# Spreading the gate rows of a routed FFN over the partitions: by DMA through a DRAM scratch in place of TensorE products

## The chip, the cores and the metric

The kernel runs on one core of a Trainium2 chip. The metric is the device time of one execution in microseconds (us). The engines are called PE (TensorE), DVE (VectorE), ACT (ScalarE), POOL (GpSimd) and SP (SyncE, which here only issues DMAs).

## What is computed

Four layers work on 512 tokens of width 128: an attention over a graph (L0_gnn), a feed-forward layer with 8 experts of which each token takes one (L0_ffn), a cosine attention (L1_gnn), and a feed-forward layer in which each token takes two of 8 experts (L1_ffn). Each is added to its input. The change is in the last:

```python
def _L1_ffn_ref(x, Wg, bg, W1, b1, W2, b2):
    xf = x.reshape(-1, D)
    gate_logits = xf @ Wg + bg
    top_w, top_i = jax.lax.top_k(gate_logits, TOP_K)
    top_w = jax.nn.softmax(top_w, axis=-1)
    w_dense = jnp.sum(jax.nn.one_hot(top_i, E) * top_w[..., None], axis=1)
    out = jnp.zeros_like(xf)
    for e in range(E):
        h = jax.nn.gelu(xf @ W1[e] + b1[e], approximate=False)
        out = out + w_dense[:, e:e + 1] * (h @ W2[e] + b2[e])
```

Here E is 8, the tokens are 512, the hidden width is 512.

## The kernel before, in words

All engines run programs written out by hand, and wait for each other by semaphores. The order on each engine is the order of its code.

In the last layer the activations are kept turned: 128 channels on the partitions, 512 tokens along the row. Each fp32 product is made of three products of a high and a low half. For expert e, `hidden(e)` on PE (line 1753) makes 4 tiles of 128x512 with three products each; ACT's `hidden(e)` (line 821) applies Gelu to each and casts the high halves of tiles 1 and 3; DVE's `split_hidden` (line 1199) casts the high halves of tiles 0 and 2 and makes all low halves. `expert_out(e)` on PE (line 1779) makes the second layer, 12 products into PSUM bank 4 + e % 2. It waits for `h_lo_s` (DVE's low halves), and for `part_made` at least e - 1, since bank 4 + e % 2 is read by DVE's `weigh(e - 2)`. PE's order is: hidden(0), the gate's logits, hidden(1), expert_out(0), hidden(2), transposes of the gate, expert_out(1), and then hidden(e), expert_out(e - 1) for e from 3 to 7.

`weigh(e)` on DVE (line 1245) computes (y + b2) * w for an expert: y from PSUM, and w from the tile `wb[:, e, :]`, which must hold expert e's weight of each of the 512 tokens, the same on all 128 partitions. POOL's `add_part` (line 469) sums the parts of experts 1 to 5 into `acc`; DVE adds the part of expert 6. Expert 7 is made in pieces at the end, by `expert_out(7)` for the first 256 tokens and `last_tile_out` for the two other tiles, while PE turns `acc` back.

How `wb` is filled before: DVE's `routing()` makes `gate`, tokens on the partitions, twice (columns 0 to 7 and 32 to 39). PE turns it into 64 rows of PSUM. DVE's `weights_split` (line 1238) makes a high and a low half of it in `wT_st`. `broadcast_weights(e)` on PE (line 1803) multiplies `wT_st` by a selection matrix `sel[:, e, :]`, which puts row e on all partitions of a PSUM bank, and ACT's `broadcast_copy(e)` (line 839) copies that bank to `wb`. Experts 0 and 1 are broadcast inside hidden(3), expert e - 1 behind hidden(e), and 6 and 7 both behind hidden(7).

`sel` lies in the input block `late` as 8 matrices of 128 columns; SP loads that block (line 398) between weight chunks 3 and 4, and then copies `sel` out of it (line 408). POOL's `split(c)` (line 445) waits for a chunk and splits it; its splits and other work stand in POOL's queue ahead of `power("ln2a")` (lines 438 and 521), whose result DVE needs for the rows that PE transposes at line 1456. `wb` lies over the raw weights of chunks 0 to 7, which are long used by then.

Of the kernel before, what the change touches and what calls it, by code (L numbers as in the profile page):

```python
# [14 lines left out]
P = 128  # L15
# [9 lines left out]
E = 8  # L25
# [14 lines left out]
def _place(table, sizes):  # L40
    at = 0
    for name, size in sizes:
# [8 lines left out]
N_LATE = _place(LATE, [("wo", D), ("w1", HID), ("wg0", KT * E), ("wkq", 2 * D), ("wg1", E), ("b2T", E), ("sum8", E), ("bg0", 1),  # L51
                       ("sel", E * P)])
ROWS = {}
# [49 lines left out]
def build(nc, x, adj, early, late, rows, ones, bd, chunks, out):  # L103
# [16 lines left out]
    with ExitStack() as ctx:  # L120
        def sb(name, shape, dt=F32):
            return ctx.enter_context(nc.sbuf_tensor(name, shape, dt))
# [31 lines left out]
        identb = sb("identb", [P, P], BF16)  # L154
        sel = sb("sel", [P, E, P], F32R)
        msgT = sb("msgT", [P, N])
# [46 lines left out]
        psum_ = sb("psum_", [P, T])  # L203
        gate = sb("gate", [P, T, 64])
        wT_st = sb("wT_st", [P, N], F32R)
        w01 = sb("w01", [P, T, 2])
# [57 lines left out]
        def tok(t):  # L264
# [11 lines left out]
            kq_copied at2_mm exp2 pv2 x3_made xT4_tr xT4_hi xT4_lo y_half h_mm h_act h_hi_s h_hi_a  # L276
            h_lo_s y_mm acc_tr lg1_mm lg1_d lg1_tanh gate1 w_tr w_st wb_mm wb_made
            part_made acc_made fin_tr out_made power_in power_out split w1_made chain_v pool_chain
# [5 lines left out]
        stacked = [sem(f"stacked{h}") for h in range(H)]  # L284
        pool_stacked = [sem(f"pool_stacked{h}") for h in POOL_HEADS]
        ld_chunks = [sem(f"ld_chunks{i}") for i in range(len(LOADS))]

# [72 lines left out]
        @block.sync  # L360
        def _(sp):
            sp.dma_start(x_sb[:, :, :], x.rearrange("p (t d) -> p t d", t=T)).then_inc(S["ld_x"], 16)
            c = early_cols("e1", "wk0")
            sp.dma_start(early_sb[:, c], early[:, c]).then_inc(S["ld_keys"], 16)
            c = early_cols("ident", "wq0")
            sp.dma_start(early_sb[:, c], early[:, c]).then_inc(S["ld_base"], 16)
            adj_t = adj.rearrange("(t p) n -> t p n", p=P)
            sp.dma_start(adj_sb[:, 0, :], adj_t[0]).then_inc(ld_adj[0], 16)
            c = early_cols("wk", "fb1")
            sp.dma_start(early_sb[:, c], early[:, c]).then_inc(S["ld_all"], 16)  # L370
            c = early_cols("wv", "wv")
            sp.dma_start(early_sb[:, c], early[:, c]).then_inc(S["ld_wv"], 16)
            for t in range(1, T):
                sp.dma_start(adj_sb[:, t, :], adj_t[t]).then_inc(ld_adj[t], 16)
            b = slice(3 * BLOCK, 4 * BLOCK)
            staged_ones = big[b, H:2 * H - 4, :]
            sp.dma_start(staged_ones, ones.rearrange("p (h n) -> p h n", h=H - 4)).then_inc(S["ld_ones"], 16)
            sp.dma_start(rows_sb[:, :], rows.partition_broadcast(P)).then_inc(S["ld_rows"], 16)
            for c in range(FRONT_CHUNKS):
                load_chunk(sp, c)  # L380

            sp.wait_ge(S["zeroed_k"], 1)
            stack_keys_hi(sp, 2)
            stack_keys_lo(sp, 2)
            stack_queries_lo(sp, 1)
            stack_keys_hi(sp, 3, (2,))
            stack_keys_lo(sp, 3)
            stack_queries_hi(sp, 2)
            stack_queries_lo(sp, 2)
            sp.wait_ge(S["ld_ones"], 16)  # L390
            stack(sp, k_st[b, 4:H, :], staged_ones, S["ones_made"])
            stack_queries_hi(sp, 3)
            stack_queries_lo(sp, 3)
            stack_keys_hi(sp, 7)
            stack_keys_lo(sp, 7)
            for c in range(FRONT_CHUNKS, 4):
                load_chunk(sp, c)
            sp.dma_start(late_sb[:, :], late).then_inc(S["ld_late"], 16)
            for c in range(4, 8):
                load_chunk(sp, c)  # L400
            sp.dma_start(bd_sb, bd.partition_broadcast(2 * BLOCK)).then_inc(S["ld_bd"], 16)
            for c in range(8, SLOTS):
                load_chunk(sp, c)

            sp.wait_ge(S["mask_made"], T)
            load_chunk(sp, SLOTS)
            sp.wait_ge(S["ld_late"], 16)
            sp.dma_start(sel[:, :, :].rearrange("p e m -> p (e m)").bitcast(F32), l_("sel")).then_inc(S["sel_made"], 16)

            sp.wait_ge(S["sb_mm"], STEPS * 2)  # L410
            for c in range(EARLY_CHUNKS, 19):
                load_chunk(sp, c)
            sp.wait_ge(S["pv1"], 4)
            for c in range(19, N_CHUNKS):
                load_chunk(sp, c)
            sp.wait_ge(S["out_made"], 1)
            store(sp, 0)

        @block.gpsimd
        def _(pool):  # L420
# [4 lines left out]
            nc.gpsimd.memset(f_sb[:, :, D:D + 1], 2.0)  # L425
            nc.gpsimd.memset(f_sb[:, :, D + 1:D + 2], 0.0)
            nc.gpsimd.memset(gate[:, :, :], 0.0)
            nc.gpsimd.memset(wT_st[:, :].bitcast(F32), 0.0).then_inc(S["zeroed"], 1)

# [132 lines left out]
        def _(act):  # L562
# [254 lines left out]

            def first_broadcast_copy():
                broadcast_copy(0)

            def hidden(e, between={}):
# [16 lines left out]

            def broadcast_copy(e):
                act.wait_ge(S["wb_mm"], e + 1)  # L840
                nc.scalar.copy(wb[:, e, :], ps[:, 6 + (e + 1) % 2, :]).then_inc(S["wb_made"], 1)

            def second_broadcast_copy():
                broadcast_copy(1)

            hidden(0, {1: logits1_copy})
            hidden(1, {1: logits1_tanh})
            hidden(2)
            for e in range(3, E):
                hidden(e, {0: first_broadcast_copy, 3: second_broadcast_copy} if e == 3 else {})  # L850
                broadcast_copy(e - 1)
            broadcast_copy(E - 1)

# [5 lines left out]
        def _(dve):  # L859
# [353 lines left out]
            def routing():  # L1213
# [19 lines left out]
                                             ALU.mult))  # L1233
                for b in (0, BLOCK):
                    last = nc.vector.tensor_tensor(gate[:, :, b:b + E], prob[:, :, :], oh[:, :, :], ALU.add)
                last.then_inc(S["gate1"], 1)

            def weights_split():

                dve.wait_ge(S["w_tr"], 1)  # L1240
                then(nc.vector.tensor_copy(wT_st[0:64, :], ps[0:64, 6, :]))
                b = slice(BLOCK, 2 * BLOCK)
                nc.vector.tensor_tensor(wT_st[b, :], ps[b, 6, :], wT_st[b, :], ALU.subtract).then_inc(S["w_st"], 1)

            def weigh(e):
                dve.wait_ge(S["y_mm"], e + 1)
                dve.wait_ge(S["wb_made"], e + 1)
                if e >= 3:
# [7 lines left out]
            split_hidden(1)  # L1256
            weights_split()
            last_e = E - 1
# [22 lines left out]
            dve.wait_ge(S["y_half"], 1)  # L1281
            dve.wait_ge(S["wb_made"], E)
            nc.vector.scalar_tensor_tensor(out=part[:, last_e % 2, front], in0=ps[:, 5, front],
# [19 lines left out]
        def _(pe):  # L1303
# [230 lines left out]
            def expert_bias(t, half):  # L1534
                mm(ps[:, TILE_BANK[t] + half, :], sel[:, 0, :], bd_st[:, half * EH * D:(half + 1) * EH * D], True, False)

# [21 lines left out]
            def last_experts(i, after):  # L1558
# [5 lines left out]
                cols = half_cols(i)  # L1564
                mm(ps[:, bank, front], sel[:, 0, :], bd_st[:, EH * D + 2 * P * i:EH * D + 2 * P * (i + 1)], True, False)
                for k in range(KT):
# [235 lines left out]

            def broadcast_weights(e):

                if e >= 2:
                    pe.wait_ge(S["wb_made"], e - 1)
                mm(ps[:, 6 + (e + 1) % 2, :], sel[:, e, :], wT_st[:, :]).then_inc(S["wb_mm"], 1)

            def first_broadcast():
                pe.wait_ge(S["w_st"], 1)  # L1810
                broadcast_weights(0)

            def second_broadcast():
                broadcast_weights(1)

            for c in (1, 2, 3, 0):
# [12 lines left out]
            for t in range(T):  # L1829
                last = nc.tensor.transpose(ps[0:64, 6, tok(t)], gate[:, t, :], ident)  # L1830
            last.then_inc(S["w_tr"], 1)
            expert_out(1)
            for e in range(3, E):
                hidden(e, {1: first_broadcast, 3: second_broadcast} if e == 3 else {})
                broadcast_weights(e - 1)
                if e == E - 1:
                    broadcast_weights(e)
                expert_out(e - 1)
# [16 lines left out]
def _layout(inputs):  # L1855
# [24 lines left out]
    bv[:, ONES_COL] = 1.0  # L1880
    sel = np.zeros((P, E, P), f)
    for e in range(E):
        sel[e, e] = sel[BLOCK + e, e] = 1.0

# [29 lines left out]
        "bg0": bg0,  # L1914
        "sel": sel.reshape(P, E * P),
    }
# [37 lines left out]
```

## Time and profile before

| | |
|---|---|
| median of 3 runs | 156.43 us (156.26 to 156.5) |
| the profiled execution's own time | 156.5 us |
| its span in the trace | 154.7 us |
| PE, DVE, ACT, POOL busy | 94%, 75%, 63%, 58% of the span |
| granted clock of PE | 0.998 of full speed |

The span is from the first to the last record; some 1.8 us lie around it. In a timeline a row gives start, length, engine, line, operation and tiles, and in brackets how long the engine had been idle and what ended that. Matmuls overlap: the distance of two starts tells more than a length. All products of `mm` have line 1305; their tiles tell them apart.

### The profile page before, as it was taken

How to read it: one execution, taken by the hardware profiler on the slowest of the kernel's cores; microseconds unless marked ns; L12 is line 12 of the kernel's file. 1: busy time of each engine (PE TensorE's matmuls, PEld its weight loads, DVE VectorE, ACT ScalarE, POOL GpSimd, SP SyncE). 2: the span in 40 equal slices, each digit the busy share in tenths (PEclk: the TensorE clock that was granted, in tenths of full speed). 3: DMA queues.
4: the chain of work that ended last, by engine and by line, in shares of the span. 5: the costliest groups of instructions: out<-in, count | busy, mean ns of one | idle time of the engine just before them, and what ended most of it. 6: DMA issues, size and time to landing. Idle time of an engine off the chain costs nothing.

```text
span 154.7 us, 2682 instructions
## 1 busy us (share of the span) xinstructions
PE 145.8 (94%) x854; PEld 109.2 (71%) x854; DVE 115.6 (75%) x330; ACT 97.5 (63%) x196; POOL 89.6 (58%) x126
## 2 busy tenths in 40 slices
PE   7698799899999999999999999989999999999991
PEld 2246486456686668887778987667888888888890
DVE  3779699667665159849988971626998999998973
ACT  3267568535888894369444357659894976876900
POOL 8879999959997999799587361440000033213030
PEclk9999999999999999999999999999999999999999
DMA  5997648999100868000000000000000000000002
GB/s 168 333 269 192 157 96 231 352 230 335 57 0 2 297 190 263 0 0 0 2 4 0 0 0 4 0 0 0 0 2 6 0 0 0 0 0 0 4 0 68
DMA packets 6925, 12.61 MB, mean 82 GB/s; under 512 B 1088, under 2 KB 1984, under 8 KB 6848
## 3 DMA queue, kind: packets, MB, share of 16 engines
q1 hardware_dynamic: 6224, 11.86, 25.7%
q0 software_dynamic: 288, 0.30, 0.9%
q10 hardware_dynamic: 400, 0.30, 0.7%
q8 instruction: 7, 0.11, 0.3%
q14 instruction: 6, 0.05, 0.1%
HBM read 10.22 MB, written 0.26 MB: 68 GB/s over the span
## 4 chain that ended last, share of the span: by engine, by line
PE 58%; POOL 11%; DMA 8%; DVE 7%; SPq 6%; ACT 4%; issue 3%; POOLq 1%; DVEq 0%; ACTq 0%
PE ps L1305 56%; DMA w_raw<-in_chunks 7%; SPq L328 5%; POOL w_lo L453 2%; DMA x_sb<-in_x 2%; POOL w_lo L454 2%; POOL root L442 2%; POOL w_hi L450 2%; POOL bd_st L514 2%; ACT big L829 1%; SPq L316 1%; DVE w_hi L1210 1%; DVE xn L894 1%; POOLq L120 1%; POOL w_adj L508 1%
## 5 line engine op out<-in xcount | busy, mean ns | idle before, releaser
L476 POOL TENSOR_TENSOR o_sb<-o_sb,part 128x512 f32<-128x512 f32 x5 | 6.9, 1383 | 39.4 <-DVE part L1251 33.3
L926 DVE CUSTOM_DVE_ANT_0 ps<-ps,mask 128x512 f32<-128x512 f32 x32 | 22.0, 704 | 6.1 <-PE ps L1305 5.9
L829 ACT ACTIVATE big<-ps,early_sb 128x512 f32<-128x512 f32 x32 | 20.8, 684 | 7.1 <-PE ps L1305 7.1
L606 ACT ACTIVATE big<-ps 128x1024 f32<-128x1024 f32 x16 | 16.4, 1027 | 6.5 <-PE ps L1305 6.2
L1305 PE MATMUL ps<-q_st,k_st 128*128 128x256 f32 x64 | 18.2, 374 | 0.0
L1305 PE MATMUL ps<-k_st,q_st 96*128 96x512 f32 x32 | 13.9, 455 | 1.7 <-DVE mx L926 0.9
L1305 PE MATMUL ps<-maskT,identb 128*128 128x512 bf16 (+3 forms) x42 | 15.0, 357 | 0.0
L1305 PE MATMUL ps<-w_hi,h_hi 128*128 128x512 f32 (+1 forms) x36 | 14.1, 392 | 0.0
L1210 DVE TENSOR_TENSOR h_lo<-big,h_hi 128x512 fp32r<-128x512 f32 x16 | 12.6, 811 | 1.2 <-ACT h_hi L837 0.9
L1305 PE MATMUL ps<-w_lo,h_hi 128*128 128x512 f32 (+1 forms) x36 | 13.3, 368 | 0.0
L1305 PEld LDWEIGHTS ps<-q_st,k_st 128*128 128x128 f32 x64 | 12.5, 195 | 0.9
L1210 DVE TENSOR_TENSOR w_hi<-big,w_hi 128x512 fp32r<-128x512 f32 x16 | 12.4, 810 | 0.5 <-ACT w_hi L837 0.3
L1073 DVE SCALAR_TENSOR_TENSOR x<-ps,gate,x 128x128 f32<-128x128 f32 x32 | 11.2, 350 | 1.0
L1305 PE MATMUL ps<-w_hi,h_lo 128*128 128x512 f32 (+1 forms) x36 | 11.9, 372 | 0.0
L442 POOL TENSOR_TENSOR root<-base,minus_half 128x1 f32<-128x1 f32 (+2 forms) x10 | 6.6, 660 | 8.2 <-DVE base L1178 5.3
L453 POOL TENSOR_TENSOR w_lo<-w_raw,w_hi 128x256 fp32r<-128x256 f32 x12 | 8.9, 744 | 1.0
L1305 PEld LDWEIGHTS ps<-k_st,q_st 96*128 96x128 f32 x32 | 5.8, 188 | 4.7 <-issue 1.5
L454 POOL TENSOR_TENSOR w_lo<-w_raw,w_hi 128x256 fp32r<-128x256 f32 x12 | 9.0, 752 | 0.0
L1305 PE MATMUL ps<-big,v_sb 128*32 128x256 f32 x128 | 8.6, 385 | 0.5 <-ACT maskT L584 0.5
L450 POOL TENSOR_SCALAR w_hi<-w_raw 128x512 fp32r<-128x512 f32 x12 | 7.9, 657 | 1.7 <-DMA w_raw<-in_chunks 1.7
L485 POOL TENSOR_SCALAR mask<-adj_sb 128x512 bf16<-128x512 int32 x4 | 7.7, 1930 | 0.3
L1305 PEld LDWEIGHTS ps<-maskT,identb 128*128 128x128 bf16 x42 | 4.1, 98 | 5.2 <-issue 2.7
(267 smaller groups left out, 405.8 us busy)
## 6 DMA issues: line engine op xcount, KB each, us to landing
w_raw<-in_chunks SPq DMA_DIRECT2D x12, 256.0 KB, 8.5
adj_sb<-in_adj SPq DMA_DIRECT2D x4, 256.0 KB, 4.9
k_raw<-in_chunks SPq DMA_DIRECT2D x4, 256.0 KB, 3.1
big<-in_chunks SPq DMA_DIRECT2D x4, 256.0 KB, 3.7
late_sb<-in_late SPq DMA_DIRECT2D x1, 988.5 KB, 8.6
sel<-late_sb SPq DMA_DIRECT2D x1, 512.0 KB, 10.1
q_raw<-in_chunks SPq DMA_DIRECT2D x2, 256.0 KB, 4.4
early_sb<-in_early SPq DMA_DIRECT2D x1, 387.0 KB, 3.3
```

The costliest lines, as they stand in the source:

```text
L328: eng.dma_start(dst.bitcast(F32), src.bitcast(F32)).then_inc(done, 16)
L442: nc.gpsimd.tensor_tensor(root[:, a:b], base[:, a:b], minus_half[:, 0:b - a], ALU.pow)\
L450: then(nc.gpsimd.tensor_scalar(hi, raw, 1.0, 0.0, ALU.mult, ALU.add))
L453: nc.gpsimd.tensor_tensor(lo[:, half_cols(0)], raw[:, half_cols(0)], hi[:, half_cols(0)], ALU.subtract)
L454: nc.gpsimd.tensor_tensor(lo[:, half_cols(1)], raw[:, half_cols(1)], hi[:, half_cols(1)], ALU.subtract)\
L485: nc.gpsimd.tensor_scalar(mask[:, t, :], adj_sb[:, t, :], 0.0, MASKED, ALU.is_equal, ALU.mult)\
L606: nc.scalar.activation(big[:, 2 * h:2 * h + 2, :], ps[:, b:b + 2, :], ACT.Exp, scale=DH ** -0.5)\
L829: nc.scalar.activation(whole[:, c, :], ps[:, (c + 1) % 4, :], ACT.Gelu, bias=e_("fb1", i, E * KT)).then_inc(S["h_act"], 1)
L926: nc.vector.tensor_tensor_reduce(out=ps[:, n % 2, :], in0=ps[:, n % 2, :], in1=mask[:, t, :], scale=1.0, scalar=-3e38, op0=ALU.add, op1=AL ...
L1073: return nc.vector.scalar_tensor_tensor(out=x2[:, t, :], in0=ps[:, bank, i * D:(i + 1) * D], scalar=gate[:, t, e:e + 1], in1=(x1 if e == 0 ...
L1210: nc.vector.tensor_tensor(low[:, c, :], whole[:, c, :], high[:, c, :], ALU.subtract)\
L1305: return nc.tensor.matmul(out_, lhsT, rhs, start=start, stop=stop, skip_group_check=True)
```

## The change

The gate is made once (8 columns), PE turns it into 8 rows, and ACT copies these to a tile `wT` on 8 partitions (`weights_copy`, behind hidden(2)). SP waits for that, stores the 8 rows (16 KB) to a scratch `w_rows` in DRAM, waits until they have landed, and issues 8 DMAs that each read one row of 2 KB onto all 128 partitions of `wb[:, e, :]`. They signal four semaphores: expert 0, expert 1, experts 2 and 3 together, experts 4 to 7 together. DVE's `weigh(e)` waits for these. DVE's `weights_split`, the 8 products and the 8 copies go. `sel` keeps one matrix, for the bias products of the first FFN, so that `late` is 1081 columns in place of 1977, and the copy of `sel` 128 in place of 1024. Two memsets on POOL go as well.

```diff
@@ sync
             sp.wait_ge(S["ld_late"], 16)
-            sp.dma_start(sel[:, :, :].rearrange("p e m -> p (e m)").bitcast(F32), l_("sel")).then_inc(S["sel_made"], 16)
+            sp.dma_start(sel[:, :].bitcast(F32), l_("sel")).then_inc(S["sel_made"], 16)
...
+            sp.wait_ge(S["w_st"], 1)
+            sp.dma_start(w_rows, wT[:, :]).then_inc(S["w_stored"], 16)
+            sp.wait_ge(S["w_stored"], 16)
+            for e in range(E):
+                sp.dma_start(wb[:, e, :], w_rows[e].partition_broadcast(P)).then_inc(spread[spread_of[e][0]], 16)
             sp.wait_ge(S["out_made"], 1)
@@ semaphores and scratch
+        WB_LOADS = [(0, 1), (1, 2), (2, 4), (4, E)]
+        spread = [sem(f"spread{a}") for a, _ in WB_LOADS]
+        spread_of = {e: (i, b - a) for i, (a, b) in enumerate(WB_LOADS) for e in range(a, b)}
+        w_rows = nc.dram_tensor("w_rows", (E, N), F32, kind="Internal").ap()
@@ gpsimd
-            nc.gpsimd.memset(gate[:, :, :], 0.0)
-            nc.gpsimd.memset(wT_st[:, :].bitcast(F32), 0.0).then_inc(S["zeroed"], 1)
@@ scalar
+            def weights_copy():
+                act.wait_ge(S["w_tr"], 1)
+                nc.scalar.copy(wT[:, :], ps[0:E, 6, :]).then_inc(S["w_st"], 1)
 
             hidden(0, {1: logits1_copy})
             hidden(1, {1: logits1_tanh})
             hidden(2)
+            weights_copy()
             for e in range(3, E):
-                hidden(e, {0: first_broadcast_copy, 3: second_broadcast_copy} if e == 3 else {})
-                broadcast_copy(e - 1)
-            broadcast_copy(E - 1)
+                hidden(e)
@@ vector
-            def weights_split():
...
+            def weights_spread(e):
+                i, count = spread_of[e]
+                dve.wait_ge(spread[i], 16 * count)
 
             def weigh(e):
                 dve.wait_ge(S["y_mm"], e + 1)
-                dve.wait_ge(S["wb_made"], e + 1)
+                weights_spread(e)
@@ tensor
             for t in range(T):
-                last = nc.tensor.transpose(ps[0:64, 6, tok(t)], gate[:, t, :], ident)
+                last = nc.tensor.transpose(ps[0:E, 6, tok(t)], gate[:, t, :], ident)
             last.then_inc(S["w_tr"], 1)
             expert_out(1)
             for e in range(3, E):
-                hidden(e, {1: first_broadcast, 3: second_broadcast} if e == 3 else {})
-                broadcast_weights(e - 1)
-                if e == E - 1:
-                    broadcast_weights(e)
+                hidden(e)
                 expert_out(e - 1)
```

How it moves instructions. PE before, from hidden(3), whose weights lie in `k_st`, to the start of expert_out(2) (`h_hi` and `h_lo` are expert 2's halves):

```order
386 L1305 MATMUL ps<-xT_hi,k_st 128x512
387 L1305 MATMUL ps<-xT_lo,k_st 128x512
388 L1305 MATMUL ps<-xT_hi,k_st 128x512
389 L1305 MATMUL ps<-wT_st,sel 128x512
390 L1305 MATMUL ps<-xT_hi,k_st 128x512
391 L1305 MATMUL ps<-xT_lo,k_st 128x512
392 L1305 MATMUL ps<-xT_hi,k_st 128x512 x2
393 L1305 MATMUL ps<-xT_lo,k_st 128x512
394 L1305 MATMUL ps<-xT_hi,k_st 128x512
395 L1305 MATMUL ps<-wT_st,sel 128x512
396 L1305 MATMUL ps<-xT_hi,k_st 128x512
```

In the changed kernel the products with `wT_st` are gone from this place and from all later ones. ACT before, from the end of hidden(2) to hidden(4):

```order
118 L829 ACTIVATE big<-ps,early_sb 128x512 x2
119 L837 CAST h_hi<-big 128x512
120 L829 ACTIVATE big<-ps,early_sb 128x512
121 L841 COPY w_raw<-ps 128x512
122 L829 ACTIVATE big<-ps,early_sb 128x512
123 L837 CAST w_hi<-big 128x512
124 L829 ACTIVATE big<-ps,early_sb 128x512 x2
125 L841 COPY w_raw<-ps 128x512
126 L837 CAST w_hi<-big 128x512
127 L841 COPY w_raw<-ps 128x512
```

And ACT now, over the same piece:

```order
118 L834 ACTIVATE big<-ps,early_sb 128x512 x2
119 L842 CAST h_hi<-big 128x512
120 L846 COPY wT<-ps 8x512
121 L834 ACTIVATE big<-ps,early_sb 128x512 x2
122 L842 CAST w_hi<-big 128x512
123 L834 ACTIVATE big<-ps,early_sb 128x512 x2
124 L842 CAST w_hi<-big 128x512
```

One copy of 8 rows stands ahead of hidden(3), and the copies to `w_raw` (that is `wb`) are gone. SP's queue now ends so:

```order
33 L320 DMA v_sb<-in_chunks 128x512
34 L422 DMA w_rows<-wT 8x512
35 L425 DMA w_raw<-w_rows 128x512 x8
36 L328 DMA out_x<-x 128x2x128
37 L120 UNCONDITIONAL_BRANCH
```

The store and the eight reads are new; they stand behind the last chunk's load and ahead of the store of the result.

## Rows read from the trace of the kernel before

**Rows 1.** The chain of work that ended last, its longest piece: start us, us, what.
```profile
114.95 27.05 PE ps L1305 x117
```
**Rows 2.** Groups of instructions of the last layer: busy us, mean ns, idle before.
```profile
L1305 PE MATMUL ps<-wT_st,sel 128*128 128x512 f32 x8 | 3.0, 394 | 0.0
...
L841 ACT COPY w_raw<-ps 128x512 f32<-128x512 f32 x8 | 4.6, 587 | 0.0
```
**Rows 3.** Timeline of PE: first broadcast, start of expert_out(2), start of hidden(7).
```profile
118.26 0.40 PE L1305 MATMUL ps<-wT_st,sel 128*128 128x512 f32 x1
...
121.06 0.39 PE L1305 MATMUL ps<-h_hi,k_st 128*128 128x512 f32 x1
...
141.12 0.40 PE L1305 MATMUL ps<-xT_hi,w_big 128*128 128x512 f32 x1
```
**Rows 4.** Timeline of ACT: a small copy and its follower, hidden(2)'s last cast, hidden(3).
```profile
105.57 0.58 ACT L812 COPY lgT<-ps 16x512 f32<-16x512 f32 x1
106.06 0.61 ACT L837 CAST h_hi<-big 128x512 fp32r<-128x512 f32 x1
...
115.83 0.62 ACT L837 CAST h_hi<-big 128x512 fp32r<-128x512 f32 x1
118.46 0.69 ACT L829 ACTIVATE big<-ps,early_sb 128x512 f32<-128x512 f32 x1 [2.00 <-PE ps L1305]
```
**Rows 5.** Timeline of DVE: weights_split, weigh(0), and the starts of experts 3 and 4.
```profile
115.41 0.68 DVE L1241 CAST wT_st<-ps 64x512 fp32r<-64x512 f32 x1
...
119.72 0.75 DVE L1251 SCALAR_TENSOR_TENSOR o_sb<-ps,late_sb,w_raw 128x512 f32<-128x512 f32 x1 [0.48 <-ACT w_raw L841]
...
122.06 0.42 DVE L1208 CAST w_hi<-big 128x512 fp32r<-128x512 f32 x1
...
127.03 0.41 DVE L1208 CAST h_hi<-big 128x512 fp32r<-128x512 f32 x1
```
**Rows 6.** Timelines of DVE, POOL and PE at the end of the last layer.
```profile
145.96 1.29 DVE L1210 TENSOR_TENSOR w_hi<-big,w_hi 128x512 fp32r<-128x512 f32 x2
...
147.38 1.29 POOL L476 TENSOR_TENSOR o_sb<-o_sb,part 128x512 f32<-128x512 f32 x1 [6.09 <-DVE w_hi L1210]
...
148.78 0.69 DVE L1279 TENSOR_TENSOR o_sb<-o_sb,part 128x512 f32<-128x512 f32 x1 [0.68 <-POOL o_sb L476]
...
149.53 0.66 PE L1846 MATMUL ps<-early_sb,o_sb 128*128 128x128 f32 x4
```
**Rows 7.** DMA issues at 151.7, 49.6, 21.5 and 5.4 us: KB, us from issue to landing.
```profile
out_x<-x SPq DMA_DIRECT2D x1, 128.0 KB, 1.8
...
k_raw<-in_chunks SPq DMA_DIRECT2D x1, 256.0 KB, 2.4
...
w_raw<-in_chunks SPq DMA_DIRECT2D x1, 256.0 KB, 2.8
...
rows_sb<-in_rows SPq DMA_DIRECT2D x1, 264.0 KB, 7.2
```
**Rows 8.** The chain again: from a DVE result to the products that waited for it.
```profile
102.86 0.44 DVE xT_lo L1183
...
103.43 2.80 PE ps L1305 x17
```
**Rows 9.** Timeline of SP: four loads of 256 KB issued one behind the other.
```profile
49.56 1.76 SPq L316 DMA_DIRECT2D k_raw<-in_chunks  x4
```
**Rows 10.** The load of `late`, and the timeline from POOL's gap to the second norm's transposes.
```profile
late_sb<-in_late SPq DMA_DIRECT2D x1, 988.5 KB, 8.6
...
33.75 0.62 POOL L450 TENSOR_SCALAR w_hi<-w_raw 128x512 fp32r<-128x512 f32 x1 [1.72 <-DMA w_raw<-in_chunks]
...
47.95 0.17 DVE L887 TENSOR_SCALAR base<-mv 128x2 f32<-128x2 f32 x1
48.49 0.74 POOL L442 TENSOR_TENSOR root<-base,minus_half 128x2 f32<-128x2 f32 x1
49.74 0.59 PE L1456 MATMUL ps<-early_sb,xn 128*128 128x128 f32 x2 [0.22 <-DVE xn L894]
```

More of the change, by code:

```diff
@@ L51 @@
 N_LATE = _place(LATE, [("wo", D), ("w1", HID), ("wg0", KT * E), ("wkq", 2 * D), ("wg1", E), ("b2T", E), ("sum8", E), ("bg0", 1),
-                       ("sel", E * P)])
+                       ("sel", P)])
 ROWS = {}
@@ L154, in build @@
         identb = sb("identb", [P, P], BF16)
-        sel = sb("sel", [P, E, P], F32R)
+        sel = sb("sel", [P, P], F32R)
         msgT = sb("msgT", [P, N])
@@ L203, in build @@
         psum_ = sb("psum_", [P, T])
-        gate = sb("gate", [P, T, 64])
-        wT_st = sb("wT_st", [P, N], F32R)
+        gate = sb("gate", [P, T, E])
+        wT = sb("wT", [E, N])
         w01 = sb("w01", [P, T, 2])
@@ L276, in build @@
             kq_copied at2_mm exp2 pv2 x3_made xT4_tr xT4_hi xT4_lo y_half h_mm h_act h_hi_s h_hi_a
-            h_lo_s y_mm acc_tr lg1_mm lg1_d lg1_tanh gate1 w_tr w_st wb_mm wb_made
+            h_lo_s y_mm acc_tr lg1_mm lg1_d lg1_tanh gate1 w_tr w_st w_stored
             part_made acc_made fin_tr out_made power_in power_out split w1_made chain_v pool_chain
@@ L425, in _ @@
             nc.gpsimd.memset(f_sb[:, :, D:D + 1], 2.0)
-            nc.gpsimd.memset(f_sb[:, :, D + 1:D + 2], 0.0)
-            nc.gpsimd.memset(gate[:, :, :], 0.0)
-            nc.gpsimd.memset(wT_st[:, :].bitcast(F32), 0.0).then_inc(S["zeroed"], 1)
+            nc.gpsimd.memset(f_sb[:, :, D + 1:D + 2], 0.0).then_inc(S["zeroed"], 1)
             steps = {"n": 0}
@@ L816, in logits1_tanh @@
                 nc.scalar.activation(psum_[:, :], psum_[:, :], ACT.Tanh, scale=0.5).then_inc(S["lg1_tanh"], 1)
-            def first_broadcast_copy():
-                broadcast_copy(0)
             def hidden(e, between={}):
@@ L837, in hidden @@
                         nc.scalar.copy(high[:, c, :], whole[:, c, :]).then_inc(S["h_hi_a"], 1)
[L839 to L844, printed above, removed]
+            def weights_copy():
+                act.wait_ge(S["w_tr"], 1)
+                nc.scalar.copy(wT[:, :], ps[0:E, 6, :]).then_inc(S["w_st"], 1)
             hidden(0, {1: logits1_copy})
@@ L1233, in routing @@
                                              ALU.mult))
-                for b in (0, BLOCK):
-                    last = nc.vector.tensor_tensor(gate[:, :, b:b + E], prob[:, :, :], oh[:, :, :], ALU.add)
-                last.then_inc(S["gate1"], 1)
-            def weights_split():
[L1240 to L1243, printed above, removed]
+                nc.vector.tensor_tensor(gate[:, :, :], prob[:, :, :], oh[:, :, :], ALU.add).then_inc(S["gate1"], 1)
+            def weights_spread(e):
+                i, count = spread_of[e]
+                dve.wait_ge(spread[i], 16 * count)
             def weigh(e):
                 dve.wait_ge(S["y_mm"], e + 1)
-                dve.wait_ge(S["wb_made"], e + 1)
+                weights_spread(e)
                 if e >= 3:
@@ L1256, in _ @@
             split_hidden(1)
-            weights_split()
             last_e = E - 1
@@ L1281, in _ @@
             dve.wait_ge(S["y_half"], 1)
-            dve.wait_ge(S["wb_made"], E)
+            weights_spread(last_e)
             nc.vector.scalar_tensor_tensor(out=part[:, last_e % 2, front], in0=ps[:, 5, front],
@@ L1534, in expert_bias @@
             def expert_bias(t, half):
-                mm(ps[:, TILE_BANK[t] + half, :], sel[:, 0, :], bd_st[:, half * EH * D:(half + 1) * EH * D], True, False)
+                mm(ps[:, TILE_BANK[t] + half, :], sel[:, :], bd_st[:, half * EH * D:(half + 1) * EH * D], True, False)
             def experts_tile(t, after):
@@ L1564, in last_experts @@
                 cols = half_cols(i)
-                mm(ps[:, bank, front], sel[:, 0, :], bd_st[:, EH * D + 2 * P * i:EH * D + 2 * P * (i + 1)], True, False)
+                mm(ps[:, bank, front], sel[:, :], bd_st[:, EH * D + 2 * P * i:EH * D + 2 * P * (i + 1)], True, False)
                 for k in range(KT):
@@ L1801, in last_tile_out @@
                 last.then_inc(S["y_half"], 1)
[L1803 to L1814, printed above, removed]
             for c in (1, 2, 3, 0):
@@ L1880, in _layout @@
     bv[:, ONES_COL] = 1.0
-    sel = np.zeros((P, E, P), f)
-    for e in range(E):
-        sel[e, e] = sel[BLOCK + e, e] = 1.0
+    sel = np.zeros((P, P), f)
+    sel[0] = sel[BLOCK] = 1.0
     sum8 = np.zeros((P, E), f)
@@ L1914, in _layout @@
         "bg0": bg0,
-        "sel": sel.reshape(P, E * P),
+        "sel": sel,
     }
```

## The prediction

> **What bounds the kernel now.** I read the chain of waits first. From the transposes of the gate on, it is TensorE (PE) alone for 27.05 us [rows 1]: 117 products in a row, so each product taken out of this stretch is time, as long as nothing else becomes late. The groups of instructions give the size of what the change takes out: 8 products of `sel` with `wT_st` on PE and 8 copies of 128x512 on ScalarE (ACT), 587 ns each [rows 2]. A matmul's own 394 ns is a pipelined length; the pitch is what counts. The chain's 27.05 us over 117 products is 0.231 us each; from the start of the first broadcast at 118.26 to expert 2's second layer at 121.06 lie 12 products, 0.233 us each [rows 1, 3]. I use 0.233.
>
> Then I read each engine's timeline from 114 to 122 us. ACT has a gap of 2.00 us ahead of 118.46, in which it waits for PE [rows 4]. VectorE (DVE) splits the weights from 115.41 in two instructions, the first of which is 0.68 us,, and does the first weighing (`weigh(0)`) at 119.72, after 0.48 us of idle that ended with ACT's copy [rows 5]. That weighing is the place of the whole change: expert 2's second layer writes the PSUM bank that it reads, so PE may start it only when `part_made` is 1. Before, it is done at 119.72 + 0.75 = 120.47 and PE starts at 121.06 [rows 3, 5]: a cover of 0.59 us.
>
> **What goes.** On PE, 8 products x 0.233 = 1.86 us. Three of them stand before expert 2's second layer, three more before expert 7's first layer, two behind it. The last two do not shorten the end. There the path goes round PE: DVE's last low half ends at 145.96 + 1.29 = 147.25, POOL's sum starts at 147.38, DVE's sum ends at 148.78 + 0.69 = 149.47, PE's transposes follow at 149.53 [rows 6]. All of that hangs on expert 7's first layer, which starts at 141.12 [rows 3], not on the second layer of 6, so PE arrives 0.47 us earlier and waits. Worth at the end: 6 x 0.233 = 1.40 us, before any new stall. DVE's 1.4 us or so of splitting and one small sum of gate rows are worth nothing: DVE comes to `weigh(0)` early and waits there. ACT's 8 copies, 4.6 us [rows 2], lie in gaps while it waits for PE, and are worth nothing either. The narrower transposes (8 rows out in place of 64) still stream 128 columns each: nothing.
>
> **What comes on the path.** I lay out the new way to `weigh(0)`:
> - PE's transposes end at 114.95 [rows 1]; nothing ahead of them is touched but a small DVE sum.
> - ACT is busy with expert 2. Its last cast starts at 115.83 and is 0.62 long; a copy of 16x512 at 105.57 lets the next instruction start 0.49 later, 0.09 before its own end [rows 4]. So the new copy of 8x512 starts at about 116.35 and ends 0.58 later, 116.93. It fills the 2.00 us gap, so it costs ACT nothing.
> - SyncE (SP) waits for it alone; all its loads are issued by then. Its store of 16 KB: nearest row the 128 KB store to DRAM from an idle queue, 1.8 us from issue to landing [rows 7]. Fewer bytes, same way: 1.8, lower end 1.5, upper 2.1. Landed at 116.96 + 1.80 = 118.76.
> - SP then issues eight reads of 256 KB, 128 rows of 2 KB each. Nearest rows: a chunk of the same size and row length issued on a quiet queue with three behind it, 2.4 us, and another, 2.8 [rows 7]. I take their middle, 2.6, from an issue at 118.80. Landed at 121.40; lower end 2.2. The row that looks most like it, a 264 KB load spread over 128 partitions from the same DRAM bytes, took 7.2 us, but behind a full queue [rows 7]; that is a rival below.
> - DVE starts at 121.44, 0.75 long: 122.19. From DVE's end to a waiting product 0.13 pass (102.86 + 0.44 to 103.43) [rows 8]. PE starts expert 2's second layer at 122.32.
>
> Without the wait PE would be there at 121.06 - 3 x 0.233 = 120.36. So the change adds a stall of **1.96 us**, and of the 0.59 us of cover nothing is left. Expert 7's first layer, and with it the end, moves by +1.96 - 1.40 = **+0.56 us**.
>
> The Trainium skill, "DMA: Bandwidth & Descriptors", section "Anatomy of one DMA", puts a DMA at a fixed 2.0 us or so, most of it the receipt of the write, plus bytes over 436 GB/s; it speaks against a path of two transfers in series. By it, as an estimate, the store takes 2.04 and the first read 2.60 us, together 0.24 us over mine, and the time would be 157.1. The trace has a store at 1.8, which is below it.
>
> Is anything else late next? The queued work behind the waiting DVE instruction is expert 2's low halves 2 and 3. A cast of 0.42 and two low halves of 1.29 together [rows 5, 6] end at 122.19 + 1.71 = 123.9; PE wants the last at 122.32 + 9 x 0.233 = 124.4. Fine. DVE is done with expert 3 by 127.03 before [rows 5], so 1.7 us later by 128.75; PE's second layer of expert 3 starts at 122.32 + 24 x 0.233 = 127.9 and wants the last half at 130.0. DVE needs 4.97 us for one expert without a gap (122.06 to 127.03) [rows 5], PE 24 x 0.233 = 5.6, so DVE catches up. The later reads leave SP every 0.44 us (four loads in 1.76) [rows 9], the eighth at about 122; the weighings that need them stand 4 to 5 us apart. SP's own store of the result is at 151: nothing is queued behind.
>
> **The early part.** `sel` shrinks from 1024 to 128 columns in the `late` block, so that this load carries 448 KB less, and the copy to `sel` too. The load is issued just ahead of chunk 4, for which POOL stands idle 1.72 us [rows 10]. At the size of that load (988.5 KB in 8.6 us) 448 KB are far more than 1 us, so POOL comes well over 0.5 us earlier to its powers for `ln2a`. Before, their input is there at 47.95 + 0.17 = 48.12, and POOL starts at 48.49, held by its own queue; with the hand-over of 0.13 as at the end (147.25 to 147.38) it could start at 48.25 [rows 6, 10]. PE's transposes at 49.74 waited 0.22 us, its weight load somewhat more [rows 10], and from there the chain of waits runs on PE alone until the third norm's sums, far behind. So I take **-0.24 us**. Lower bound 0 (PE or ACT holds it); more than 0.24 can't come, as the input isn't earlier. Two memsets fewer on POOL at the start cost and give nothing: POOL waits for DVE there.
>
> **Sum.** +0.56 - 0.24 = +0.32 on the profiled execution's 156.5 (span 154.7 and 1.8 around it), which lies 0.07 over the median of the three runs. Forecast: **156.8 us**. A measurement of this kernel can tell about 0.2% (0.31 us) from no change, so this stands on the edge of what is seen.
>
> **The rivals.**
> 1. *The round trip is short.* If store and read take 3.7 us in place of 4.4, the stall is 1.26 and the end -0.38: 156.1. For it: the quietest read took 2.4, the store has an eighth of the bytes of the one shown. Against: no row is under 1.8. It is faster by over 0.2% from a round trip of 3.77 us down. Chance 0.18.
> 2. *No early gain.* Some other work holds PE at 50 to 52 us (ACT's exponentials, a table load); then +0.56: 157.1. Chance 0.22.
> 3. *Reading one row 128 times is slow.* The eight reads fetch the same 2 KB of DRAM from all DMA engines. If the first lands after 4 us, the end is at +1.7, 158.2; with the 7.2 us of the row in [rows 7], at +4.9, 161.4, as each further us of the read is a us of PE. Against: that row stood behind other loads. Chance 0.10.
> 4. *The change doesn't do what it says*: the order shows the products and copies gone and the reads issued, so only a wait placed elsewhere could make this so. Chance 0.02.
>
> **How the numbers follow.** The forecast's own case (round trip 4.0 to 4.9 us, early gain there) has 0.48 and spans 156.4 to 157.3. About half of it lies within 0.2%, half above. Same: 0.24 + 0.04 of rival 1's upper edge + 0.03 of rival 2 = 0.31. Slower: 0.24 + 0.19 + 0.10 + 0.01 = 0.54. Faster: 0.14 of rival 1 and 0.01 = 0.15. The range goes from 156.0 (rival 1 with 3.6 us) to 158.0 (no early gain and a round trip of 5.3 us), leaving out the slow read and the rest of rival 1.
>
> **What would show it.** In the changed profile: PE waits about 2 us ahead of the products of expert 2's second layer, ended by DVE's weighing; DVE's wait before that is ended by the DMA from the scratch, near 121.4 less the early shift; store to landing near 1.8, first read near 2.6; the late load lands sooner, POOL's gap at chunk 4 is gone, and PE's transposes stand at about 49.5; at the end PE waits about 0.5 us for the sum. Wrong would be: no PE wait there (the path to `weigh(0)` is shorter than I think), or a second PE wait at a later expert, or the expected early shift missing.

## The result, and the profile after

The changed kernel takes 157.97 us (median of 20 executions, 156.14 to 161.54) against 155.99 us before (20 executions, 155.35 to 157.22). The ratio is 1.0097 with a 95% interval of 1.0076 to 1.0117: about 1% slower. (The interval leaves out executions over 1.5% above the fastest of their kernel, here four of the changed kernel, all with a lowered clock, and is therefore below the ratio of the two medians.) The forecast was 156.8 us, slower, in a range of 156.0 to 158.0: the way and the range hold, but the rise against before is 1.5 us by the ratio and 2.0 us by the medians, where +0.3 us was forecast.

The profiled execution of the changed kernel took 158.53 us (span 156.7), 2.03 us more than the one of before. PE's timeline, at the place of [rows 3]:

```profile
117.22 0.40 PE L1300 MATMUL ps<-xT_hi,k_st 128*128 128x512 f32 x1
...
119.79 0.40 PE L1300 MATMUL ps<-xT_hi,k_st 128*128 128x512 f32 x1
122.10 0.47 PE L1300 MATMUL ps<-h_hi,k_st 128*128 128x512 f32 x1 [1.91 <-issue]
...
123.18 0.63 PE L1300 MATMUL ps<-h_lo,k_st 128*128 128x512 f32 x1
123.60 1.05 PE L1300 MATMUL ps<-h_hi,k_st 128*128 128x512 f32 x2
...
126.52 0.39 PE L1300 MATMUL ps<-xT_hi,k_st 128*128 128x512 f32 x1
...
151.58 0.66 PE L1825 MATMUL ps<-early_sb,o_sb 128*128 128x128 f32 x4 [0.36 <-DVE o_sb L1274]
```

Three things are to be seen. The first is the wait ahead of expert 2's second layer: the next product would have come at 119.79 + 0.233 = 120.02 and comes at 122.10, 2.08 us late. The second was not forecast: from about 123 us two products in a row begin 0.43 us apart in place of 0.233. The twelve products from 122.10 to 126.52 take 4.42 us; twelve at 0.233 are 2.80. The third is the wait of about 0.4 us at the end for DVE's sum, as the prediction has it for the two products behind hidden(7).

The forecast signs of the early part are there too: POOL no longer waits for chunk 4, and PE's transposes of the second norm start at 48.83 in place of 49.74. Of these 0.91 us, 0.52 go at 74.28, where PE now waits for DVE's `h_lo`, a wait that the first profile of before does not have; 0.34 are left at hidden(3). Run 6 shows all of this without the change.

Stretches of one microsecond tell why the products are slow (after the stretch and its length: PE, PEld, DVE, ACT and POOL busy, with the instructions that lie in it in whole or in part; the granted clock as a share of full speed; DMA share; GB/s). After:

```profile
121.00:122.00 1.00, 0.00 (x0) 0.00 (x0) 0.75 (x2) 0.91 (x2) 0.00 (x0) 1.00 0.78 195
122.00:123.00 1.00, 0.90 (x4) 0.80 (x5) 0.97 (x4) 0.09 (x1) 0.00 (x0) 1.00 0.99 313
123.00:124.00 1.00, 1.00 (x4) 0.74 (x3) 1.00 (x3) 0.00 (x0) 0.00 (x0) 0.50 0.99 367
...
125.00:126.00 1.00, 1.00 (x4) 0.81 (x3) 1.00 (x3) 0.00 (x0) 0.00 (x0) 0.50 0.89 340
126.00:127.00 1.00, 1.00 (x5) 0.78 (x5) 0.97 (x2) 0.00 (x0) 0.93 (x1) 0.79 0.14 41
```

The granted clock is 1.00 while PE waits, falls to 0.50 (1.2 in place of 2.4 GHz) 0.9 us after it has begun again, and is back within the 127th microsecond. The kernel before has 1.00 in all of these. But the burst of reads (367 GB/s) ends at the same time, so that this profile alone does not say which of the two, PE's wait or the burst, made the clock fall.

DVE's timeline, which answers to [rows 5], shows what the wait hangs on:

```profile
121.25 0.75 DVE L1247 SCALAR_TENSOR_TENSOR o_sb<-ps,late_sb,w_raw 128x512 f32<-128x512 f32 x1 [3.90 <-DMA w_raw<-w_rows]
```

`weigh(0)` ends at 122.00, and PE starts 0.10 us later. (PE's own row calls its wait "issue", that is, it names nobody; in run 1 the row at this place names this result of DVE.)

And SP's timeline shows the two transfers that answer to [rows 7]:

```profile
116.59 0.34 SPq L422 DMA_DIRECT2D w_rows<-wT  x1
118.08 3.75 SPq L425 DMA_DIRECT2D w_raw<-w_rows  x8
```

From the store's issue to the first read's is 1.49 us, from there to DVE's start 3.17. The first read's own time to landing is 3.1 us. The other seven profiles with these two transfers in them (runs 1 to 4 and 10 to 12) have 4.6 to 5.0 us from the store's issue to DVE's start, against 4.66 here, and PE's delay is 2.40, 2.28 and 2.34 us in the three of them in which PE waits for it (runs 1, 3 and 4), against 2.08 here.

The profiled pair then adds up so: wait +2.08, products -1.40, slow clock +1.62, and PE is 0.34 us earlier when it comes to hidden(3) (117.22 against the first broadcast at 118.26, which stood three products, 0.70, behind the start of hidden(3)): together +1.96 of the measured +2.03.

The mean granted clock of each execution splits the 20 into two groups:

| changed kernel | executions | median us |
|---|---|---|
| clock 0.997 or more | 8 | 156.88 |
| clock 0.989 or less | 12 | 158.25 |
| before, all | 20 | 155.99 |

With the clock whole the change costs +0.89 us. Wait and products alone give 2.08 - 1.40 = +0.68 from this profile, and +0.88 to +1.00 from the three others. Where the clock falls it costs 1.37 us more.

### The profile page after: what moved, and what is told of

Read it like the earlier page. It is cut to its first block, busy times and chain, and to the rows that moved or that the text cites. A ratio compares the mean times of both kernels' runs of the same rounds, so it can differ in the third digit from the quotient of the medians.

```text
span 156.7 us, 2663 instructions
## 1 busy us (share of the span) xinstructions
PE 147.0 (94%) x846; PEld 109.0 (70%) x846; DVE 114.8 (73%) x327; ACT 94.1 (60%) x189; POOL 88.3 (56%) x124
## 4 chain that ended last, share of the span: by engine, by line
PE 77%; DVE 11%; issue 4%; ACT 3%; DMA 2%; POOLq 1%; POOL 0%; DVEq 0%; SPq 0%
PE ps L1300 72%; DMA q_st<-h_lo 2%; DVE x L1074 2%; PE ps L1366 1%; DVE w_hi L1211 1%; DVE ps L927 1%; ACT big L834 1%; POOLq L120 1%; DVE h_lo L976 1%; DVE x L1256 1%; ACT xn L800 1%; PE ps L1424 1%; DVE xT_lo L1184 1%; DVE h_lo L915 1%; DVE w_hi L1209 0%
## 5 line engine op out<-in xcount | busy, mean ns | idle before, releaser
L1300 PEld LDWEIGHTS ps<-w_hi,h_lo 128*128 128x128 f32 x36 | 6.6, 188 | 2.0 <-DVE h_lo L976 0.9
```

The lines of the kernel that those rows point to most:

```text
L1300: return nc.tensor.matmul(out_, lhsT, rhs, start=start, stop=stop, skip_group_check=True)
```

## The experiments

Two theories for the slow products. **A**: PE had been idle for 2 us, and its clock falls for that. **B**: the burst of 2 MB onto all partitions slows PE or its clock. Twelve runs follow.

**1. PE kept busy in its wait (e1).** Nine products of the idle tile, read by nobody, ahead of the wait:

```diff
+                if e == 2:
+                    keep_warm(9, 7)
                 if e >= 2:
                     pe.wait_ge(S["part_made"], e - 1)
```

> The changed kernel, with nine products of the idle tile into the free bank 7 ahead of the wait for weigh(0) in expert 2's second layer, so that PE works through its 2 us of waiting. In the changed kernel's profile PE waited 1.91 us there and its granted clock was 0.5 from 123 to 126 us, where twelve products took 4.42 us and not 2.80. Theory A (the clock fell because PE had been idle): the clock stays at 1.0 in this run, the twelve products take about 2.8 us, the stall itself stays, and the time is 1.6 us below a profiled run of the changed kernel, some 0.3 us (ratio 1.002) over the kernel before. Theory B (the burst of 2 MB of reads slows PE, or its clock): the clock falls to 0.5 all the same, and the ratio stays near 1.01.

Measured: 156.85 us, ratio 1.0056 (1.0026 to 1.0086). Ten of twelve executions have a clock of 0.996 or more, with a median of 156.76 us; the other two, at 0.984 and 0.989, took 159.31 and 160.02, and no trace says what happened in them (a wait that outlasts the nine products would do it; not tried). In the profile the wait is still there (DVE's is 4.26 us, and expert 2's second layer starts 2.40 us late), but the clock is whole, and its twelve products take 2.85 us (122.39 to 125.24) in place of 4.42:

```profile
122.39 0.50 PE L1300 MATMUL ps<-h_hi,k_st 128*128 128x512 f32 x1 [0.28 <-DVE o_sb L1247]
...
125.24 0.40 PE L1300 MATMUL ps<-xT_hi,k_st 128*128 128x512 f32 x1
```

The stretch from 123 to 125 us, in the same columns as above:

```profile
123.00:125.00 2.00, 2.00 (x10) 1.64 (x9) 1.97 (x5) 0.00 (x0) 0.00 (x0) 1.00 0.90 271
```

The same burst runs at 271 GB/s here, and at 369 GB/s in the microsecond behind, at a clock of 1.00. So the burst does not slow a busy PE here. The change costs 0.8 us then, not the 0.3 expected: the delay of 2.40 us is 0.44 longer than forecast, which is about the difference.

**2. Nothing waits for the round trip (e2).** Expert 2's second layer goes to bank 7, which is free by then, and `weigh(0)` stands behind all low halves of expert 2:

```diff
-                nc.vector.scalar_tensor_tensor(out=dst, in0=ps[:, 4 + e % 2, :], ...
+                nc.vector.scalar_tensor_tensor(out=dst, in0=ps[:, 7 if e == 2 else 4 + e % 2, :], ...
...
-                bank = 4 + e % 2
+                bank = 7 if e == 2 else 4 + e % 2
...
-                if e >= 2:
+                if e >= 3:
                     pe.wait_ge(S["part_made"], e - 1)
...
-                split_hidden(e, [0, 1])
+                split_hidden(e, [0, 1] if e > 2 else [0, 1, 2, 3])
                 weigh(e - 2)
-                split_hidden(e, [2, 3])
+                split_hidden(e, [2, 3] if e > 2 else [])
```

> The changed kernel, with expert 2's second layer in PSUM bank 7 in place of 4, so that it need not wait for weigh(0), and with weigh(0) behind DVE's four low halves of expert 2. The DMA round trip is the same, but nothing on PE waits for it. Theory A: no PE wait ahead of expert 2's second layer, clock 1.0 throughout; the six products (1.40 us) and the early shift (0.33 us) are kept: ratio about 0.989. Theory B: the reads still slow PE or its clock, by 1.6 us: ratio about 1.00. If the loss were from the two transfers themselves being somewhere else on the path, the ratio would stay over 1.00.

Measured: 154.68 us (8 executions, 154.4 to 155.6), ratio 0.9919 (0.9889 to 0.9950), and again, beside run 12 of this list, 155.1 us (12 executions), ratio 0.9950 (0.9913 to 0.9987). It beats both kernels. The same two transfers and the same burst are in it, and DVE still waits for the first read; only PE does not. Its timeline from hidden(3)'s last product into expert 2's second layer has no gap:

```profile
120.04 0.40 PE L1300 MATMUL ps<-xT_hi,k_st 128*128 128x512 f32 x1
120.27 0.40 PE L1300 MATMUL ps<-h_hi,k_st 128*128 128x512 f32 x1
```

DVE's timeline has `weigh(0)` half a microsecond later than the changed kernel, still waiting for the read:

```profile
121.77 0.75 DVE L1247 SCALAR_TENSOR_TENSOR o_sb<-ps,late_sb,w_raw 128x512 f32<-128x512 f32 x1 [2.49 <-DMA w_raw<-w_rows]
```

In 19 of the 20 executions the clock is 0.998 or more. The gain over before is 1.4 us the first time and 0.9 the second, against 1.40 for the six products. A further 0.33 us of an early shift, which the expectation counts with, can't be seen in these.

**3. The load of `late` at its old size (e3).**

```diff
-                       ("sel", P)])
+                       ("sel", P), ("pad", 7 * P)])
...
+        "pad": np.zeros((P, 7 * P), f),
```

> The changed kernel, with the block late padded back to its 1977 columns (the pad is read by nothing), so that only this load has its old size. If the earlier load is what moved PE's transposes of the second norm from 49.74 to about 49.4, they are back near 49.7 and the time is 0.3 us (0.2%) over the changed kernel's, ratio about 1.012. If the copy of sel or the two memsets did it, nothing changes.

Measured: 158.12 us, ratio 1.0112 (1.0055 to 1.0168): no different from the changed kernel within its spread. In its profile POOL does not wait for chunk 4, though the load has its old size, and PE's transposes of the second norm are at 49.22. The expectation that they go back to 49.7 failed. (They stand at 48.83 in the changed profile, not at the 49.4 that this expectation and that of run 6 name.) Four of the six executions have a clock of 0.989 or less.

**4. The burst later (e5).** The reads of experts 2 to 7 wait for expert 2's second layer:

```diff
             for e in range(E):
+                if e == 2:
+                    sp.wait_ge(S["y_mm"], 3)
                 sp.dma_start(wb[:, e, :], w_rows[e].partition_broadcast(P))...
```

> The changed kernel, with the reads of experts 2 to 7 issued only when expert 2's second layer is done, so that the two first reads alone run while PE waits and the burst comes 4 to 5 us later. Theory A: PE waits as before and the clock falls as before, right behind the wait; ratio about 1.01. Theory B: the clock is 1.0 in expert 2's second layer, and falls, if at all, with the burst. If the first read lands sooner without six more behind it, the wait is shorter than 1.9 us.

Measured: 157.29 us, ratio 1.0111 (1.0068 to 1.0155). Two of six executions have a clock of 0.989 or 0.988 and took 158.25 and 158.26; the other four, at 0.999 or more, 156.55 to 157.48. The profile is one of the four: PE waits 2.17 us and its clock stays whole, after a wait longer than the 1.91 us in the changed kernel's profile, behind which it fell. The first read does not land sooner for having one follower in place of seven (3.4 us in the median of the two reads). For A it is half an answer: behind a wait of 2 us the clock falls only in some executions.

**5. No scratch (e4).** The DMAs read the rows from SBUF:

```diff
-            sp.dma_start(w_rows, wT[:, :]).then_inc(S["w_stored"], 16)
-            sp.wait_ge(S["w_stored"], 16)
             for e in range(E):
-                sp.dma_start(wb[:, e, :], w_rows[e].partition_broadcast(P))...
+                sp.dma_start(wb[:, e:e + 1, :], wT[e:e + 1, :].unsqueeze(1).to_broadcast([1, P, N]))...
```

> The changed kernel without the scratch: the eight DMAs read the rows of wT straight from SBUF, one partition onto 128, so that the store and its landing (1.45 us in the changed profile) are gone from the path. If the stall is the sum of the two transfers, PE's wait ahead of expert 2's second layer falls from 1.9 to about 0.5 us, the clock no longer falls, and the ratio is about 0.993. If 128 reads of one partition are slow (all of them from one row of SBUF), the first read takes well over 3.1 us and the stall stays or grows.

Measured: 209.49 us, ratio 1.344. The second of the two expectations holds, far beyond what I had thought: the first read, 256 KB from one partition, lands after 11.8 us, and the stretch around its landing shows at what rate (same columns as above):

```profile
120.00:130.00 10.00, 1.37 (x3) 1.16 (x4) 2.19 (x4) 1.29 (x3) 0.00 (x0) 0.72 0.91 28
```

The DMA engines are 91% busy and move 28 GB/s. Read this way, straight from one partition, the rows come far later than through the scratch in DRAM.

**6. The kernel before, once more (e6).** No edit.

> The kernel before, unchanged, for a second profile. The prediction took 0.24 us for an earlier start of the second norm's transposes (49.74 us in the first profile, 49.4 in the changed one, but 49.22 with the load padded back). If the load is the cause, POOL again waits for chunk 4 and the transposes are again at about 49.7. If it is only the spread between executions, they are found at 49.2 or so and POOL's wait is shorter or gone.

Measured: 156.01 us, ratio 0.9999 (0.9966 to 1.0031). Its profile answers to [rows 10], first with POOL's timeline at chunk 4:

```profile
33.78 0.62 POOL L450 TENSOR_SCALAR w_hi<-w_raw 128x512 fp32r<-128x512 f32 x1
```

and then with PE's at the second norm:

```profile
48.62 0.59 PE L1456 MATMUL ps<-early_sb,xn 128*128 128x128 f32 x2
```

POOL starts chunk 4 at 33.78 with no wait at all, and the transposes are at 48.62, 1.12 us earlier than in the first profile of the same code. POOL's wait for chunk 4 is something that one execution had and the other did not. In all, three of eight profiles with the load at its old size have such a wait (1.72, 1.44 and 1.04 us: before, runs 8 and 12), and one of six with the smaller load (0.73 us, run 11).

**7. The wait without the burst, on the kernel before (e7).** Four stores of 16 KB, one behind the other, and PE waits for the last:

```diff
+        scratch = nc.dram_tensor("scratch", (4, E, N), F32, kind="Internal").ap()
...
+            sp.wait_ge(S["w_st"], 1)
+            for i in range(4):
+                sp.dma_start(scratch[i], wT_st[0:E, :].bitcast(F32)).then_inc(S["idled"], 16)
+                sp.wait_ge(S["idled"], 16 * (i + 1))
...
+                if e == 2:
+                    pe.wait_ge(S["idled"], 64)
```

> The kernel before, with four stores of 16 KB to a scratch one behind the other (1.5 us each) behind weights_split, and PE waiting for the last ahead of expert 2's second layer: a PE wait of about 1.9 us at the same place, but no burst of reads. Theory A (idle PE lets the clock fall): a good part of the executions have a mean granted clock of about 0.989 and are some 1.5 us longer than the others; the others are 1.9 us over the kernel before. Theory B (the burst does it): all executions keep a clock of 0.995 or more.

Measured: 158.44 us, ratio 1.0168 (1.0122 to 1.0213). The profile has the wait, and a whole clock behind it:

```profile
122.59 0.47 PE L1310 MATMUL ps<-h_hi,k_st 128*128 128x512 f32 x1 [2.35 <-DMA scratch<-wT_st]
```

Five of six executions keep a clock of 0.996 or more (158.07 to 158.97), one falls to 0.989 (159.07): fewer than A wanted, so that a third theory came up, **C**: it takes the wait and the burst together.

**8 and 9. The wait with the burst, on the kernel before (e10), and run 7 again beside it (e11).** Two stores, and then eight reads of 256 KB into SBUF that is no longer used, for the first of which PE waits:

```diff
+            sp.wait_ge(S["w_st"], 1)
+            for i in range(2):
+                sp.dma_start(scratch, wT_st[0:E, :].bitcast(F32)).then_inc(S["idled"], 16)
+                sp.wait_ge(S["idled"], 16 * (i + 1))
+            sp.wait_ge(S["y_mm"], 2)
...
+            for e in range(E):
+                sp.dma_start(free[e], scratch[e].partition_broadcast(P)).then_inc(S["burst" if e else "landed"], 16)
...
+                if e == 2:
+                    pe.wait_ge(S["landed"], 16)
```

> The kernel before (products and copies kept), with two chained stores of 16 KB and then eight reads of 256 KB from the scratch into SBUF that nothing uses any more; PE waits for the first read ahead of expert 2's second layer. That is a wait of about 2 us with the burst behind it, as in the changed kernel, on the old code. In the runs so far a mean granted clock of 0.99 or less came in 16 of 26 executions with wait and burst, in 3 of 12 with the wait and no burst beside it, in 2 of 32 with the burst and PE kept busy. Theory A (the wait alone): e10 and e11 show the low clock equally often. Theory C (wait and burst together): e10 shows it in about half, e11 in few. Either way e10's executions with a full clock are about 2 us over the kernel before.

> The kernel before with four chained stores and PE waiting 2.5 us for the last, unchanged from its first run (5 of 6 executions at a clock of 0.996 or more, 158.1 to 159.0 us), beside e10 on the same chip: theory A wants as many low clocks as in e10, theory C few or none.

Measured: 159.80 us, ratio 1.0199 (1.0130 to 1.0269), and 159.37 us, ratio 1.020 (1.014 to 1.026). Both have the low clock in three of six executions, as A has it. The profile of run 9 (no burst) caught one; first PE's row behind the wait, then the stretches in the same columns:

```profile
123.43 0.77 PE L1310 MATMUL ps<-h_hi,k_st 128*128 128x512 f32 x1 [2.23 <-DVE w_hi L1215]
```

```profile
122.00:123.00 1.00, 0.00 (x0) 0.00 (x0) 0.97 (x3) 1.00 (x4) 0.00 (x0) 1.00 0.10 16
123.00:124.00 1.00, 0.57 (x2) 0.51 (x3) 1.00 (x3) 0.55 (x2) 0.00 (x0) 0.70 0.00 0
124.00:125.00 1.00, 1.00 (x4) 0.81 (x3) 0.97 (x3) 0.00 (x0) 0.47 (x1) 0.50 0.00 0
...
126.00:127.00 1.00, 1.00 (x4) 0.77 (x4) 1.00 (x2) 0.00 (x0) 0.00 (x0) 0.59 0.00 0
```

The clock is 0.50 with 0 GB/s moved. That settles that the burst is not needed. Whether it makes the fall more frequent stays open: with a wait and no burst beside it the clock is low in 6 of 18 executions (runs 4, 7 and 9), with both in 19 of 32 (the changed kernel, runs 3 and 8), which is too few to tell.

That the wait is what matters is seen against the executions without it: 1 of 44 with both transfers and no wait of PE (runs 2 and 10 to 12), 2 of 12 with the wait filled (run 1), and 4 of 71 of the kernel before (8 of run 6, and 63 measured beside the runs). So the clock also falls now and then without this wait; no trace shows one of those.

**10 to 12. The early term, on the faster version (e9, e12, e13).** Run 2 with the padded load of run 3, and then both again side by side on one chip:

> The version with expert 2's second layer in bank 7, with the block late padded back to 1977 columns. That version's times lie within 0.5 us of each other (154.4 to 154.9), so that the early term shows: 0.24 to 0.33 us longer (about 154.95 us) if the smaller load moves the second norm, the same 154.68 if it does not.

> The version with expert 2's second layer in bank 7 again, on the same chip as its twin with the padded load: 154.7 us, ratio 0.991 to 0.992.

> The same version with the padded load, beside e12. In separate calls the pad stood at 155.44 against 154.68 us. If the smaller load is worth something, the pad is again 0.3 to 0.8 us longer; if the difference was between chips or calls, both have the same median within 0.2 us.

Measured: with the pad 155.44 us (ratio 0.9950) the first time; side by side 155.10 without and 154.99 with it (12 executions each, 0.9950 and 0.9942). The first difference of 0.76 us to run 2 did not come back. The smaller load is worth nothing that these runs can tell, but their intervals are about 0.4% to either side, so that they can't exclude the forecast 0.24 us (0.15%).

## Why the prediction was right in the way and short in the size

The mechanism was right: the stall, and most of its size. That the time lies in the range is in part luck: 157.97 us is 0.03 under the upper bound, and that bound was set for a longer round trip and a missing early gain, not for the slow clock that brings the median there.

- **The wait.** Forecast: the round trip of store and read puts `weigh(0)` on the path, and PE waits 1.96 us. Measured 2.08. The mechanism stands: run 2 takes PE's wait away with the two transfers left as they are, and the time falls below before. Of the parts, the store was 1.49 in place of 1.80 us and the read 3.1 in place of 2.6; the two errors nearly cancel in this profile. Over the profiles of runs 1, 3 and 4 they do not: PE's delay is 2.28 to 2.40 us there, 0.3 to 0.4 over the forecast, mostly by the read (3.2 to 3.4 us up to DVE's start).
- By the fit of the Trainium skill, "DMA: Bandwidth & Descriptors", section "Anatomy of one DMA", as an estimate, store and read are 2.04 and 2.60 us, 4.64 together. That section's fit is for DMAs that GpSimd issues; these are SP's. Measured were 1.49 and 3.17 up to DVE's start, 4.66 together: the fit's sum is nearer than the forecast's 4.4, but its store is 0.55 us too long, where the forecast's is 0.31, and its read as short as the forecast's.
- **What the products give back.** Forecast: six of eight products, 1.40 us, the last two lost in a wait for the sum. The wait of about 0.4 us at the end is in the profile, and run 2 gains 1.4 and 0.9 us.
- **The early part, -0.24 us: this step failed in its ground.** It took POOL's wait of 1.72 us in [rows 10] for a property of the kernel. Run 6 has the same code without that wait, and run 11 has a wait of 0.73 us with the smaller load. The step also had the chain run on PE alone from the second norm on; in the changed profile PE waits 0.52 us at 74.28 for DVE, as it does in run 6 (0.49 us at 74.08). One row of one execution was read as a cost that is always there. Without this term +0.32 becomes +0.56, and with a delay of 2.28 to 2.40 in place of 1.96 it becomes +0.88 to +1.00, which covers the +0.89 measured with the clock whole. That the smaller load gives nothing is not shown, only that 0.24 us is below what these runs can tell: PE comes to hidden(3) at 116.58 to 117.63 us in the eight profiles with the load at its old size, and at 116.52 to 117.47 in the six with the smaller one.
- **The clock: a term that the prediction lacks.** It priced the wait as its own length and took 0.233 us for every product behind it. By their mean clock, 12 of 20 executions have products at half the clock, in the profiled one for some 3 us behind the wait: +1.62 us in the profile, +1.37 between the medians of the two groups. With a half clock in just over half of the executions this is the larger part of what was missed. The Trainium skill, "TensorE: Matmul & The Clock Gate", section "What's actually happening", has a gate that halves the clock by how busy PE has lately been, and whose phase is not tied to the kernel's. The traces agree: the same code with the same wait fell in 4 of 12 executions (runs 7 and 9). The longest wait of PE in the profile of before is 1.0 us, so no row there priced one of 2; the prediction should have named that price as unknown.
- **The rivals.** The short round trip (chance 0.18) did not come: store and read took 4.6 to 5.0 us. The slow read of one row did not come from DRAM (3.1 us), but from SBUF it did (11.8). "No early gain", 157.1 us at a chance of 0.22, comes nearest in its number to the executions with a whole clock, whose median is 156.88, but by another reason: nothing held PE at 50 to 52 us, and the kernel before has the early start too in run 6.

## What to carry to other kernels

A wait of TensorE can cost more than its length: here one of 2 us cost 1.4 to 1.6 us more in 12 of 20 executions, in products at half the clock. Better than to fill it is to let the engine go on, as another PSUM bank did here, which turned +1.0% into -0.5 to -0.8%. A round trip through DRAM (4.6 to 5.0 us here) is cheap if whoever waits for it has a buffer to spare, and dear if a bank is waiting. And before a wait in one profile carries a term of a sum, look at a second execution of the same kernel.

## What the runs showed of the hardware

- The granted clock fell to 0.50 for a little over 3 us behind a PE wait of 1.9 to 2.5 us. By the mean clock this was so in 25 of 50 executions with such a wait (the changed kernel 12 of 20, run 3 in 4 of 6, runs 4, 7, 8 and 9 in 9 of 24), against 7 of 127 where PE had no such wait or was kept busy in it. Four profiles caught it: PE had been at work again for 0.9 us (the changed kernel), 0.1 (run 3) and 1.0 (run 8) when the clock fell, and in run 9 the fall and PE's start came together.
- A wait's length did not decide it within this span: behind 1.91 us the clock fell (the changed kernel), behind 2.17 and 2.35 us it stayed whole (the profiles of runs 4 and 7).
- Eight reads of 256 KB, each from one 2 KB row in DRAM onto 128 partitions, moved at 313 to 383 GB/s in the changed kernel's profile from 122 to 126 us. From one partition of SBUF the same moved at 28 GB/s, with the DMA engines 91% busy (run 5, 120 to 130 us).
- A 16 KB store to DRAM took 1.47 to 1.49 us from its issue to the next issue that waited for it in seven of eight profiles, 0.3 us less than the 128 KB store of [rows 7] from issue to landing; in run 1 it took 1.80.
